# Transfers that lay out queries and keys, each issued behind its own producer, in a two-layer macaron block

### What is the reference?

```python
x = x + 0.5 * _L0_ffn_ref(_layernorm(x), ...)    # low-rank feed-forward
x = x + _L0_attn_ref(_layernorm(x), ...)         # 16 heads of 8, causal softmax, layer norm, Wo
x = x + 0.5 * _L0_ffn_ref(_layernorm(x), ...)
x = x + 0.5 * _L1_ffn_ref(_layernorm(x), ...)    # shared + 8 routed experts, top 2
x = x + _L1_attn_ref(_layernorm(x), ...)         # 16 heads, 2nd-order Taylor map of q.k (features of 16), heads of 64
x = x + 0.5 * _L1_ffn_ref(_layernorm(x), ...)
```

### What was edited?

In both steps the one wait of SyncE ahead of 24 transfers becomes several, each before the first group's transfers that need it; the other groups follow without waits. The order within each group changes with it, the number and the sizes of the transfers don't. In `qkv0` the high parts go first (`hi_ready` is raised by ScalarE for each high part), then the low part of the queries, then that of the keys.

```diff
             def qkv0(h, it, _n, step):
-                sp.wait_ge(h.dve, drained(h, it, step, "k"))
                 for g in range(NG):
                     rows = slice(32 * g, 32 * g + 32)
-                    for dst, parts in ((h.q0a, (h.q0h, h.q0h, h.q0l)), (h.kall, (h.k0h, h.k0l, h.k0h))):
-                        for a, part in enumerate(parts):
-                            sp.dma_start(dst[32 * a:32 * a + 32, g, :], part[rows, :]).then_inc(h.qk0_laid[g], 16)
+
+                    def lay(dst, a, part):
+                        sp.dma_start(dst[32 * a:32 * a + 32, g, :], part[rows, :]).then_inc(h.qk0_laid[g], 16)
+
+                    if g == 0:
+                        sp.wait_ge(h.hi_ready, it * 2 + 1)
+                    lay(h.q0a, 0, h.q0h)
+                    lay(h.q0a, 1, h.q0h)
+                    if g == 0:
+                        sp.wait_ge(h.hi_ready, it * 2 + 2)
+                    lay(h.kall, 0, h.k0h)
+                    lay(h.kall, 2, h.k0h)
+                    if g == 0:
+                        sp.wait_ge(h.dve, drained(h, it, step, "q"))
+                    lay(h.q0a, 2, h.q0l)
+                    if g == 0:
+                        sp.wait_ge(h.dve, drained(h, it, step, "k"))
+                    lay(h.kall, 1, h.k0l)
...
             def qk1(h, it, _n, step):
-                sp.wait_ge(h.dve, drained(h, it, step, "k1"))
                 for n in range(4):
                     rows = slice(32 * n, 32 * n + 32)
-                    for dst, parts in ((h.q1a, (h.q1h, h.q1h, h.q1l)), (h.k1a, (h.k1h, h.k1l, h.k1h))):
-                        for a, part in enumerate(parts):
-                            sp.dma_start(dst[32 * a:32 * a + 32, n:NPAIR:4, :], part[rows, :, :])\
-                              .then_inc(h.qk1_laid[n], 16)
+
+                    def lay(dst, a, part):
+                        sp.dma_start(dst[32 * a:32 * a + 32, n:NPAIR:4, :], part[rows, :, :])\
+                          .then_inc(h.qk1_laid[n], 16)
+
+                    if n == 0:
+                        sp.wait_ge(h.hi_ready, it * 4 + 2)
+                    lay(h.q1a, 0, h.q1h)
+                    lay(h.q1a, 1, h.q1h)
+                    if n == 0:
+                        sp.wait_ge(h.dve, drained(h, it, step, "q1"))
+                    lay(h.q1a, 2, h.q1l)
+                    if n == 0:
+                        sp.wait_ge(h.hi_ready, it * 4 + 4)
+                    lay(h.k1a, 0, h.k1h)
+                    lay(h.k1a, 2, h.k1h)
+                    if n == 0:
+                        sp.wait_ge(h.dve, drained(h, it, step, "k1"))
+                    lay(h.k1a, 1, h.k1l)
```

### What does the profiler show before the change?

How to read it: one execution, slowest core, us unless ns; L and a number is a source line. 1 busy time by engine, 2 the same in 40 slices (tenths; PEclk the granted TensorE clock), 3 DMA queues, 4 the chain that set the end, 5 groups by cost and what they waited for, 6 DMA issues and landing times. The chain is left out here.

```text
span 1437.5 us, 28155 instructions
## 1 busy us (share of the span) xinstructions
PE 1276.6 (89%) x10796; PEld 775.5 (54%) x10820; DVE 944.4 (66%) x2923; ACT 723.6 (50%) x1245; POOL 437.3 (30%) x763
## 2 busy tenths in 40 slices
PE   5799788998889898899889998899988998889998
PEld 3554564456644466445664456544565445644456
DVE  6996487347974479734897448864488546874257
ACT  3166436644366444664446543575435753456443
POOL 1024102650026400363013630046300462017730
PEclk9899999999999999999999999999999999999999
DMA  4100001000020000100101000010010100011000
GB/s 121 45 3 1 8 23 45 2 8 17 7 52 2 9 22 10 45 1 9 30 2 45 2 9 23 6 47 2 8 30 1 46 1 1 1 52 45 2 2 15
DMA packets 37206, 28.83 MB, mean 20 GB/s; under 512 B 7960, under 2 KB 36304, under 8 KB 37072
## 3 DMA queue, kind: packets, MB, share of 16 engines
q1 hardware_dynamic: 37072, 27.04, 7.0%
HBM read 5.90 MB, written 2.10 MB: 6 GB/s over the span
## 5 line engine op out<-in xcount | busy, mean ns | idle before, releaser
L1013 DVE TENSOR_REDUCE left<-bank 128x4 f32<-128x512 f32 x280 | 184.4, 682 | 28.6 <-PE bank L1277 26.9
L864 ACT ACTIVATE right<-bank 128x512 f32<-128x512 f32 x280 | 158.5, 597 | 83.1 <-PE bank L1387 74.5
L820 ACT ACTIVATE left<-bank 128x512 f32<-128x512 f32 x280 | 160.1, 599 | 78.5 <-PE bank L1298 77.3
L734 POOL TENSOR_SCALAR_AFFINE_SELECT left<-left 128x512 f32<-128x512 f32 (+1 forms) x144 | 82.5, 587 | 323.4 <-ACT left L820 289.9
L1211 PE MATMUL bank<-right,pairs 128*128 128x512 f16 x588 | 152.6, 381 | 16.1 <-DVE right L1092 8.4
L754 POOL TENSOR_SCALAR right<-right 128x1024 f32<-128x1024 f32 x168 | 151.8, 903 | 14.7
L734 POOL TENSOR_SCALAR_AFFINE_SELECT right<-right 128x256 f32<-128x256 f32 (+1 forms) x240 | 99.0, 424 | 152.4 <-ACT right L864 143.0
L1275 PE MATMUL bank<-left 128*128 128x512 f16 (+1 forms) x448 | 118.5, 314 | 28.0 <-DVE left L1013 21.6
L1113 DVE SCALAR_TENSOR_TENSOR right<-bank,right 128x128 f32<-128x128 f32 x448 | 125.7, 342 | 11.8 <-PE bank L1363 6.9
L1413 PE MATMUL bank<-right 128*32 128x256 f32 (+3 forms) x1792 | 133.1, 435 | 0.0
L1363 PEld LDWEIGHTS bank<-ew,right 128*128 128x128 f32 x896 | 114.1, 191 | 27.7 <-DVE right L1102 13.0
(11 more groups left out here) (276 smaller groups left out, 2234.2 us busy)
## 6 DMA issues: line engine op xcount, KB each, us to landing
right<-right SPq DMA_DIRECT2D x168, 64.0 KB, 2.0
left<-left SPq DMA_DIRECT2D x168, 32.0 KB, 1.8
left<-x_dram SPq DMA_DIRECT2D x7, 256.0 KB, 2.9
out_dram<-right SPq DMA_DIRECT2D x7, 256.0 KB, 2.3
left<-left SPq DMA_DIRECT2D x24, 64.0 KB, 2.0
right<-right SPq DMA_DIRECT2D x24, 32.0 KB, 1.9
wo<-wo_dram SPq DMA_DIRECT2D x1, 512.0 KB, 3.7
ew<-ew_dram SPq DMA_DIRECT2D x1, 512.0 KB, 4.6
```

Source lines behind the costliest of these rows:

```text
L734: return pool.affine_select(out=v, in_=v, compare_op=ALU.is_ge, fill=fill, base=0, pattern=[[0, heads], [1, P]], channel_multiplier=-1)
L820: act.activation(h.probs[:, g % 2, u * S:(u + 1) * S], ps[:, :], ACT.Exp).then_inc(h.act, 1)
L864: act.activation(h.wts[:, p % 2, u * S:(u + 1) * S], ps[:, :], ACT.Square, bias=1.0, scale=FEAT ** -0.5).then_inc(h.act, 1)
L1013: dve.tensor_reduce(h.bmax[:, u * NT:(u + 1) * NT], ps[:, :].rearrange("p (b k) -> p b k", k=P), AX.X, ALU.max).then_inc(h.dve, 1)
```

### How long did it take before?

| | before |
|---|---|
| time, median of 3 (us) | 1442.21 (1438.7 to 1444.28) |
| profiled execution: its time / its span (us) | 1439.49 / 1437.5 |
| granted TensorE clock, mean | 0.983 |
| TensorE matmul busy | 1276.6 us, 89% |
| TensorE weight load busy | 775.5 us, 54% |
| VectorE busy | 944.4 us, 66% |
| ScalarE busy | 723.6 us, 50% |
| GpSimd busy | 437.3 us, 30% |

### What was expected?

TensorE was taken to bound the kernel, busy 89% of the span. A third of VectorE's 19.4 us idle time, 6.5 us, and nothing for the first layer: 1442.2 - 6.5 = 1435.7, rounded to 1436 us, 8 times in 10 between 1428 and 1443.

### Faster or slower?

Change in run time: -0.49%.

The changed kernel took 1433.77 us (median of 5 runs, 1433.58 to 1434.88) against 1442.21 us (5 runs, 1438.70 to 1444.28) before. The ratio is 0.9951, with a 95% interval of 0.9936 to 0.9966: about 7 us less, 4.9 to 9.2 us. The profiled execution took 1434.88 us, its span was 1433.2 us, at a mean granted clock of 0.980. TensorE's granted clock falls to half (1.2 GHz) in short stretches whose number and place change from run to run; in the profiled executions one such stretch cost between 0.5 and 1.5 us. A single profiled span is therefore no measure of a gain of some us, and the kernel before itself spreads over 6 us: measured again later, its median was 1440.73 us (35 runs) and 1440.22 us (12 runs), so that the 8.4 us between the two medians above overstate the gain.

The account below looks back on a forecast made before the run.

Parts of the forecast that it names:

- The step that the landings come about 2.5 us earlier, which takes away most of VectorE's idle time of 19.4 us: Second layer's attention: all four groups land about 2.5 us earlier, removing most of VectorE's 17.2 us right, 2.2 us left idle.
- The step that a third of the 19.4 us reaches the end: Whole kernel: TensorE has the other stream's work, so only 6.5 us of VectorE's idle time shortens the run.
- The step that the shift has little to act on in the first layer's attention, counted as nothing: First layer's attention: VectorE waits for those transfers only 1.5 and 0.4 us in the whole span; gain counted as nothing.
- It priced the row of issues by its first six transfers: Second layer's first copy by head: one or two issues remain behind the last remainder, 0.66 + 2.0 in place of 5.4 us.
- The way to a slower kernel: an earlier second attention put against the row maxima of the other stream, 1450 us: Second attention's squares and masks meet other stream's row maxima: 2 us lost in each of 5 turns; slower chance 0.07.

Follow-up runs that it names:

- the control: The changed kernel with five idle little transfers put behind the offsets transfer instead of ahead of it: 1435.12 us against 1440.22 us before, ratio 0.9957.

### Why was the prediction right in its sum, and where its steps missed?

The prediction was 1436 us, from 1442.2 less 6.5; the kernel takes 1433.77 us, about 7 us less by the ratio. The direction, the place and the size held; two of the steps between them did not.

**The main cause.** The gain comes from the second layer's transfers. With these alone issued part by part the kernel was 3.9 us faster (2.4 to 5.2), with the first layer's alone 0.4 us (at most 1.7); the two together make 4.3 of the 7 us, with overlapping intervals. In the trace TensorE's waits for the second layer's copies by head, 2.1 us, and for the first layer's offsets, 2.9 us, are both gone. SyncE issues a transfer of this kind every 0.66 us, 24 of them keep its queue for 16 us, and the change starts that row of issues some 3 us sooner: at 404.44 in a turn whose last remainder ends at 407.52, where it used to begin 0.03 us after that end. All that hangs on the row comes sooner: the copies by head, on which the second layer's score matmuls wait, and the offsets of the other stream (the negated row maxima that its first-layer score matmuls need), which stand behind the row in the same queue. The Trainium skill, "DMA: Bandwidth & Descriptors", section "Anatomy of one DMA — SWDGE (gpsimd) path", says that any semaphore wait happens on the issuing sequencer before dispatch, and that the DMA engines themselves do not wait. The trace agrees, though these transfers are issued by SyncE: the one wait held back until 410.13 the high parts of the queries, which ScalarE had made by 406.91, and the offsets, ready at 421.76, were issued at 426.64 right behind the last of the 24.

**The step that the landings come about 2.5 us earlier, which takes away most of VectorE's idle time of 19.4 us.** Half right. The landings did come sooner: in the turn that the prediction worked out, at 410 us, the sixth transfer landed 5.4 us after the last remainder (415.53), and with the change 2.5 us after it (410.06). VectorE's idle time fell from 19.4 to 9.9 us. The step failed in reading 7 waits as 7 turns, each with its share of the 17.2 us. Four of the seven, 13.5 us, lay in the last turn alone (6.25, 2.68, 1.61 and 2.94 us), and there only the first is much shorter with the change (2.56 us); the later ones are still 1.9 to 3.0 us, as the queue gives a group only every 4 us. In the turns of the right buffers before it VectorE waited 3.7 us in all, in 3 waits. And in the turn at 410 us it had not waited: the copies had followed the last remainder by 5.46 us and now follow by 5.25, since VectorE is busy with row maxima of the other stream up to then; the 2.9 us became 0.2.

**The step that a third of the 19.4 us reaches the end.** The share was a guess for which no row stood, and the sum came out near the truth by luck, for other reasons than those given. What the trace shows, as the time by which the changed kernel runs ahead of the one before, is 0.5 to 1.2 us in each of four of the steady turns, 0.6 us for the sequence in the left buffers and 1.0 us in the last turn, where VectorE's first copies come 3.7 us sooner: some 5 us in all; the first layer adds 0.9. The first turn (1.2) and the last two figures came again in each other trace in which copies and offsets both come early; steps of half a us in a steady turn stand also in a trace whose code in that turn is that of the kernel before.

**The step that the shift has little to act on in the first layer's attention, counted as nothing.** Nearly right. The lead grows by 0.30 us in the first turn and by 0.58 us in the second, and both steps came again when the first layer's transfers alone were changed; timed, that kernel was 0.4 us faster, within its uncertainty of none.

**What the prediction left out.** It priced the row of issues by its first six transfers and did not ask what stands behind the last. In the kernel before, TensorE waited 2.9 us in three turns for the offsets; with the change it never does. How much this matters depends on where it ends. With all copies early and the offsets held back by five small idle transfers put ahead of them in the queue, 4.7 us on the mean after their producer, TensorE waited 6.8 us and the whole gain was gone (ratio 1.0005, 0.9992 to 1.0017). With the same five transfers behind the offsets the ratio was 0.9957. With four of them ahead, which makes the offsets 4.1 us late, as in the kernel before (4.0), the ratio was 0.9957 too. And with the offsets alone sent sooner, the rest as before, it was 0.9987 (0.9973 to 1.0002). The offsets are therefore a part of at most some 3 us, and the sooner copies carry the larger part in the timed runs. Compared at the same granted clock, the kernel with four ahead took 1.6 and 1.7 us longer than the one with five behind (seven executions in all), while its trace has 2.6 us of waits for the offsets. How the gain divides exactly stays open: in the turn at 240 us each of the two alone moved the work by 0.1 to 0.3 us, both together by 1.16 us, so the parts don't add.

**The way to a slower kernel: an earlier second attention put against the row maxima of the other stream, 1450 us.** It did not come. The largest step back of the changed kernel, 1.3 us between 979 and 1021 us, holds a stretch at half clock at 991 us that the profiled run before did not have.

### What carries over to other kernels?

Where one queue issues many small transfers, count the issues: what one wait ahead of them costs is paid by all that stands behind them, by another stream's little transfer too. Ask for each wait in a total in which turns it falls before multiplying it; here 13.5 of 17.2 us were the last turn, where nothing else was left to run. And where two inputs of the busiest engine are late one after the other, measure both together: in the first turn here, taking away one alone showed almost nothing.

### What did the runs show of the hardware that was not expected?

Within the on-chip memory SyncE issued one transfer every 0.64 us in the median, nearly whatever it moved: 0.64 us for 32 rows of 2 KB each, 0.63 us for 32 rows of 1 KB, 0.62 to 0.70 us for four rows of 32 bytes. Now and then one took up to 1.9 us, so that a row of 24 kept the queue for 15.4 to 18.0 us in the kernels before and after. Loads from device memory at the start were issued every 0.48 us, the last and smallest of them every 0.31 us.

The executions' own clock tells much of their spread: over the 35 of the kernel before, those at a mean granted clock of 0.978 or less took 1441.12 to 1446.47 us, those at 0.984 or more 1438.66 to 1440.6 us. Medians of a few executions can differ by a us or two for that alone.

The step in cost was sharp. By the ratios, four small transfers ahead of the offsets cost nothing against the control, and five, which is 0.6 us more in each of six turns, cost 6.9 us. The sum of TensorE's waits for the offsets in the traces rose from 2.6 us to 6.8 us between the two, by 4.2 us. If four ahead cost 1.6 us, as the few executions at the same clock say, the fifth cost some 5 us, and waits and times agree within the uncertainty of these runs.
